# Seven-product feed-forward: a fourth bank for the fifth product, another order of products, decoding in thirds, and weight sums on VectorE

### What does this kernel compute?

```python
def _L0_ffn_ref(x, gate_W_packed, gate_scales, up_W_packed, up_scales, down_W_packed, down_scales):
    BLOCK_SIZE, HIDDEN_SIZE, MLP_DIM = 32, 512, 4096
    ...
    xt = x.reshape(B * S, H)
    Wg = dequant_nvfp4(gate_W_packed, gate_scales)
    Wu = dequant_nvfp4(up_W_packed, up_scales)
    Wd = dequant_nvfp4(down_W_packed, down_scales)
    gate = jnp.einsum('th,nh->tn', xt, Wg)
    up = jnp.einsum('th,nh->tn', xt, Wu)
    gelu = jnp.tanh(0.7978845608028654 * (gate + 0.044715 * gate ** 3)) * gate * 0.5 + gate * 0.5
    inter = gelu * up
    out = jnp.einsum('tn,hn->th', inter, Wd)
    return out.reshape(B, S, H)
x = x + _L0_attn_ref(_layernorm(x, axis=-1), ...)
x = x + _L0_xattn_ref(_layernorm(x, axis=-1), L0_xattn_k, fside_S2_0, ctx_2048, ctx_2048, 8)
x = x + _L0_ffn_ref(_layernorm(x, axis=-1), ...)
```

### What does the change do?

The fifth product goes into pT in all groups but the first, and the fourth waits for bank B in its place. TensorE does the first half of the down product before P2 and not behind it. ScalarE makes the high half of a pair's second hidden block after the next pair's copy of P1. The codes are loaded and decoded by thirds, and the pieces of decoding stand at other places of VectorE's list. The sums of weight blocks move from GpSimd to VectorE. The normalised tokens have two buffers, and the moments of blocks 2 and 3 are taken at the start of the first pair.

```diff
     def load(self, sp, g):
-        sp.wait_ge(self.s_w32, g * THIRDS + W320)
         unit = bass.ds(g, 1)
...
+        for c in range(THIRDS):
+            sp.wait_ge(self.s_w32, (g - 1) * THIRDS + c + 1 + W320)
+            sp.dma_start(self.codes[:, c], self.packed[unit, :, c].rearrange("a p n -> p (a n)")).then_inc(self.s_load[c], 16)
...
+    def sums(self, dve, g, r, c):
...
+        vector.tensor_tensor(s1, a21, a22, ALU.add).then_inc(self.s_s1, 1)
+        dve.wait_ge(self.s_s1, g * 2 + c + 1)
+        vector.tensor_tensor(s2, s1, a11, ALU.subtract).then_inc(self.s_s2, 1)
+        vector.tensor_tensor(a21, a11, a21, ALU.subtract)
+        dve.wait_ge(self.s_s2, g * 2 + c + 1)
+        vector.tensor_tensor(s4, a12, s2, ALU.subtract).then_inc(self.s_sums, 1)
...
-                    for c in range(FIRST_THIRDS):
-                        weights.sums(pool, 0, 0, c, True)
...
                         weights.scaled(0, c)
+                        weights.sums(dve, 0, 0, c)
...
+        xn = [norm.xn, sb("ff_xn_odd", [P, norm.QUARTER, D], F32)]
...
-                    if not last:
-                        for c in GATE_UP:
-                            weights.sums(pool, g + 1, 1 - r, c, False)
...
             @block.tensor
+                    p5_bank, p5_free, p4_free = (pB, (s_c11, p + 1), (s_v, p + 1)) if first else (pT, (s_v, p), (s_c11, p + 1))
...
                     product(g, r, tb, first, pC, S2, T2, s_p6)
                     if start:
                         transposes(0, T4)
-                    else:
+                    if ahead:
+                        prepare(0)
+                    before(0, (0, 1, 2, 3))
+                    if not start:
                         pe.wait_ge(s_c21, p)
...
                     product(g, r, tb, first, pB, A12, B21, s_p2)
...
-                    before(0, (0, 1, 2, 3))
...
-                    pe.wait_ge(s_c11, p + 1)
-                    product(g, r, tb, first, pB, S1, T1, s_p5)
+                    pe.wait_ge(*p5_free)
+                    product(g, r, tb, first, p5_bank, S1, T1, s_p5)
...
-                    pe.wait_ge(s_v, p + 1)
+                    pe.wait_ge(*p4_free)
                     product(g, r, tb, first, pB, A22, T4, s_p4)
...
             @block.scalar
                     nc.scalar.activation(q1[:], pA[:], ACT.Copy).then_inc(s_q1, 1)
+                    if not start:
+                        if not first or tb > 2:
+                            act.wait_ge(s_d1, (p - 2) * BT)
+                        hidden_high(p - 1, tb + 1, 1)
...
+                    if not first and tb == 0:
+                        decoded_hi(act, g, r, DOWN, False)
+                    if not first and not last and tb in (1, 3):
+                        decoded_hi(act, g + 1, 1 - r, tb // 2, False)
...
-                    if not first and not last and tb in DECODED_AT:
-                        decoded_hi(act, g + 1, 1 - r, DECODED_AT[tb], False)
...
-                    hidden_high(p, tb, 1)
...
             @block.vector
+                    if start:
+                        for q in range(2, TB):
+                            moments(q, written)
+                        for q in range(2, TB):
+                            norm.shifts(dve, q)
                     dve.wait_ge(s_q1, p + 1)
                     dve.wait_ge(s_p6, p + 1)
                     sum_of(u2[:], pC, q1[:], s_u2)
...
                         hidden_low(p - 1, tb + 1, 1)
-                    dve.wait_ge(s_p2, p + 1)
-                    sum_of(c_block(0, 0), pB, q1[:], s_c11)
...
+                    if steady and tb == 0:
+                        bits(written, h, 0)
+                    if not first and tb == 0:
+                        decoded_lo(dve, g, r, DOWN)
+                    if steady and tb == 1:
+                        bits(written, h, 1)
+                        values(written)
+                    if steady and tb == 2:
+                        weights.scaled(rh, 1)
+                        weights.sums(dve, h, rh, 1)
+                        bits(written, h, DOWN)
+                    if steady and tb == 3:
+                        decoded_lo(dve, h, rh, 1)
+                    dve.wait_ge(s_p2, p + 1)
+                    sum_of(c_block(0, 0), pB, q1[:], s_c11)
...
-                    sum_of(v[:], pB, u2[:], s_v)
+                    sum_of(v[:], pB if first else pT, u2[:], s_v)
...
                     sum_of(c_block(0, 1), pA, v[:], s_c12)
...
+                    if steady and tb == 0:
+                        values(written)
+                        weights.scaled(rh, 0)
+                        weights.sums(dve, h, rh, 0)
+                    if steady and tb == 1:
+                        decoded_lo(dve, h, rh, 0)
+                    if steady and tb == 3:
+                        values(written)
+                        weights.scaled(rh, DOWN)
                     hidden(p, 0)
...
-                    if first and tb < 2:
-                        moments(tb + 2, written)
-                        norm.shifts(dve, tb + 2)
```

More of the change, by code:

```diff
@@ L836, in __init__ @@
         self.s32 = sb("weight_sums", [P, 2, 2, 3, P], F32)
-        self.s_load, self.s_w32 = sem("unit_loaded"), sem("weights32_ready")
+        self.s_load = [sem(f"third_loaded_{c}") for c in range(THIRDS)]
+        self.s_w32 = sem("weights32_ready")
         self.s_s1, self.s_s2, self.s_sums = sem("weight_sum_1"), sem("weight_sum_2"), sem("weight_sums_ready")
@@ L841, in load @@
     def load(self, sp, g):
-        sp.wait_ge(self.s_w32, g * THIRDS + W320)
         unit = bass.ds(g, 1)
[L845 to L849, removed]
+        for c in range(THIRDS):
+            sp.wait_ge(self.s_w32, (g - 1) * THIRDS + c + 1 + W320)
+            sp.dma_start(self.codes[:, c], self.packed[unit, :, c].rearrange("a p n -> p (a n)")).then_inc(self.s_load[c], 16)
+            sp.dma_start(self.scale[:, c], self.scales[unit, :, c].rearrange("a k n -> k (a n)").unsqueeze(1).to_broadcast(
+                [KS, P // KS, D])).then_inc(self.s_load[c], 16)
     def slot(self, r, c):
@@ L855, in bits @@
     def bits(self, dve, g, c):
-        if c == 0:
-            dve.wait_ge(self.s_load, (g + 1) * 32)
+        dve.wait_ge(self.s_load[c], (g + 1) * 32)
         dve.wait_ge(self.s_w32, g * THIRDS + c + W320)
@@ L876, in scaled @@
                                      ALU.mult).then_inc(self.s_w32, 1)
[L878 to L883, removed]
+    def sums(self, dve, g, r, c):
+        dve.wait_ge(self.s_w32, g * THIRDS + c + 1 + W320)
         a11, a21, a12, a22 = (self.w32[:, self.slot(r, c), :, o * P:(o + 1) * P] for o in range(4))
         s1, s2, s4 = (self.s32[:, c, :, o, :] for o in range(3))
[L886 to L892, removed]
+        vector = self.nc.vector
+        vector.tensor_tensor(s1, a21, a22, ALU.add).then_inc(self.s_s1, 1)
[4 more added lines that the diff above has]
+        vector.tensor_tensor(s4, a12, s2, ALU.subtract).then_inc(self.s_sums, 1)
 class Norm:
@@ L943, in shifts, with normed @@
                                             op0=ALU.mult, op1=ALU.mult).then_inc(self.s_shift, 1)
-    def normed(self, X, n):
-        self.nc.scalar.activation(self.xn[:, n % self.QUARTER, :], X[:, n, :], ACT.Identity,
+    def normed(self, X, n, to=None):
+        to = self.xn if to is None else to
+        self.nc.scalar.activation(to[:, n % self.QUARTER, :], X[:, n, :], ACT.Identity,
                                   bias=self.shift[:, n:n + 1], scale=self.rstd[:, n:n + 1]).then_inc(self.s_xn, 1)
@@ L1209, in feed_forward @@
         STEPS = 2 * THIRDS
-        DECODED_AT = {0: 0, 2: 1, 3: DOWN}
         def over_groups(engine, body):
@@ L1218, in over_groups, with x_operand @@
             body(GROUPS - 1, 1, False, True)
-        def x_operand(k):
-            xn = norm.xn
-            return {B11: xn[:, 0:2, 0:H], B21: xn[:, 0:2, H:2 * H], B22: xn[:, 2:4, H:2 * H], T3: xn[:, 2:4, 0:H],
+        def x_operand(tb, k):
+            n = xn[tb % 2]
+            return {B11: n[:, 0:2, 0:H], B21: n[:, 0:2, H:2 * H], B22: n[:, 2:4, H:2 * H], T3: n[:, 2:4, 0:H],
                     T1: t_sum[:, 0], T2: t_sum[:, 1], T4: t_sum[:, 2]}[k]
@@ L1246, in decoded_hi @@
                 if not first:
-                    act.wait_ge(s_d1, (g - 1) * (TB * BT))
+                    act.wait_ge(s_d1, ((g - 1) * TB + 1) * BT)
                 nc.scalar.activation(d_hi[:, r], weights.w32[:, weights.slot(r, c)], ACT.Copy, scale=D_FACTOR).then_inc(s_whi, 1)
@@ L1286, in x_sums @@
                     pool.wait_ge(norm.s_xn, BT * (q + 1))
-                    b12 = norm.xn[:, 2:4, 0:H]
-                    nc.gpsimd.tensor_tensor(x_operand(T1), b12, x_operand(B11), ALU.subtract).then_inc(s_t1, 1)
-                    nc.gpsimd.tensor_tensor(x_operand(T3), x_operand(B22), b12, ALU.subtract).then_inc(s_t3, 1)
+                    past(pool, s_tr, XOPS * q)
+                    b12 = xn[q % 2][:, 2:4, 0:H]
```

(86 more changed lines are left out.)

### Where does the old version spend its time?

How to read it: one execution, slowest core, us unless ns; L and a number is a source line. 1 busy time by engine, 2 the same in 40 slices (tenths; PEclk the granted TensorE clock), 3 DMA queues, 4 the chain that set the end, 5 groups by cost and what they waited for, 6 DMA issues and landing times.

```text
span 1680.8 us, 28317 instructions
## 1 busy us (share of the span) xinstructions
PE 1463.0 (87%) x10976; PEld 976.3 (58%) x10976; DVE 1397.0 (83%) x2021; ACT 564.9 (34%) x877; POOL 458.1 (27%) x353
## 2 busy tenths in 40 slices
PE   4778888769999766789999999999999999989998
PEld 3556666424444354556666666666676666666665
DVE  5778898659999976688888888888888878888876
ACT  3756677522232033322222222222222222222221
POOL 3546666646566431200100101101101100100100
PEclk9889999979999878899999999999999999999999
DMA  7556743121111000011011011011011011011002
GB/s 243 152 164 193 203 128 101 40 64 44 38 44 38 13 20 19 1 38 39 1 40 38 1 40 38 1 40 38 1 40 38 1 40 38 1 40 38 1 1 101
DMA packets 60274, 90.75 MB, mean 54 GB/s; under 512 B 4916, under 2 KB 38196, under 8 KB 59608
## 3 DMA queue, kind: packets, MB, share of 16 engines
q1 hardware_dynamic: 52720, 69.76, 13.5%
q10 hardware_dynamic: 7400, 18.89, 4.2%
HBM read 61.31 MB, written 27.26 MB: 53 GB/s over the span
## 4 chain that ended last, share of the span: by engine, by line
DVE 35%; PE 14%; issue 9%; ACT 4%; POOL 1%; DVEq 1%; DMA 1%; SPq 0%; POOLq 0%; ACTq 0%
DVE ff_gate_up L1559 7%; DVE residual L1519 5%; DVE ff_gate_up L1538 4%; PE ff_p_down L1356 4%; PE ff_p_c L1338 3%; PE ff_p_b L1338 3%; PE ff_p_a L1338 3%; DVE ff_p_p_p L1559 3%; DVE ctx_transposed L1543 2%; DVE sign_bits L864 2%; DVE ff_w_lo L1263 2%; DVE weights L874 2%; ACT ff_gate_up L1447 2%; ACT ff_p L1465 2%; DVE magnitude_bits L870 2%
## 5 line engine op out<-in xcount | busy, mean ns | idle before, releaser
L1447 ACT ACTIVATE ff_gate_up<-ff_gate_up 128x512 f32<-128x512 f32 x128 | 80.7, 630 | 610.9 <-DVE ff_gate_up L1559 610.9
L1338 PE MATMUL ff_p_b<-norm_t,ff_w_hi 128*128 128x256 f16 x768 | 211.6, 276 | 51.9 <-DVE ff_gate_up L1559 50.1
L887 POOL TENSOR_TENSOR weight_sums<-weights 128x256 f32<-128x256 f32 x32 | 25.4, 795 | 821.9 <-DVE weights L874 821.9
L1338 PE MATMUL ff_p_b<-ctx_transposed,ff_w_hi 128*128 128x256 f16 x768 | 210.7, 274 | 0.0
L1338 PE MATMUL ff_p_b<-norm_t,ff_w_lo 128*128 128x256 f16 x768 | 210.7, 274 | 0.0
L1015 PE MATMUL p_conv<-pairs_hi,toeplitz_halves 128*128 128x512 f16 x640 | 194.8, 382 | 11.7 <-POOL pairs_lo L1034 11.4
L1356 PE MATMUL ff_p_down<-ff_down_hi,norm_t 128*128 128x512 f16 x512 | 195.3, 382 | 1.5 <-DVE ctx_transposed L1543 1.2
L1356 PE MATMUL ff_p_down<-ff_down_lo,norm_t 128*128 128x512 f16 x512 | 195.1, 381 | 0.0
L1356 PE MATMUL ff_p_down<-ff_down_hi,ctx_transposed 128*128 128x512 f16 x512 | 195.0, 381 | 0.0
L344 POOL TENSOR_TENSOR p_lo<-p,p_hi 128x512 f16<-128x512 f32 x128 | 152.8, 1198 | 122.4 <-ACT p_hi L583 122.2
L1519 DVE SCALAR_TENSOR_TENSOR residual<-ff_p_down,residual 128x512 f32<-128x512 f32 x256 | 163.8, 681 | 0.9 <-PE ff_p_down L1356 0.9
(11 more groups left out here) (172 smaller groups left out, 3400.7 us busy)
## 6 DMA issues: line engine op xcount, KB each, us to landing
qk_rows<-qk SPq DMA_DIRECT2D x96, 128.0 KB, 2.0
qk_stacked<-qk_rows SPq DMA_DIRECT2D x64, 192.0 KB, 2.9
codes<-packed SPq DMA_DIRECT2D x16, 768.0 KB
code_scales<-scales SPq DMA_DIRECT2D x16, 768.0 KB
toeplitz_rows<-norm_t ACTq DMA_DIRECT2D x16, 640.0 KB, 5.1
toeplitz_halves<-toeplitz_rows SPq DMA_DIRECT2D x32, 256.0 KB, 3.0
ctx_natural<-ctx_natural_in ACTq DMA_DIRECT2D x8, 512.0 KB, 3.8
ctx_transposed<-ctx_t ACTq DMA_DIRECT2D x4, 1024.0 KB, 6.2
```

Source lines behind the costliest of these rows:

```text
L1338: last = nc.tensor.matmul(bank[:, c, :], w_[:, r, c, e, w, :], x_[:, tb, x, e, :], start=(n == 0), stop=(n == 5))
L1447: nc.scalar.activation(cc[:, n, 0], cc[:, n, 0], ACT.Gelu_apprx_tanh, scale=GU_OUT).then_inc(s_gelu, 1)
```

### How fast was the old version?

| | before |
|---|---|
| median of 3 runs | 1681.83 us (1680.65 to 1687.28) |
| profiled execution: time, span | 1682.67 us, 1680.8 us |
| granted TensorE clock, mean of the span | 0.959 |
| busy, TensorE / VectorE / ScalarE / GpSimd | 87% / 83% / 34% / 27% |
| chain that ended last: VectorE / TensorE / issue / ScalarE | 35% / 14% / 9% / 4% |

### Did it help?

Run time went down by 4.2%.

The changed kernel takes 1614.09 us (median, 1610.86 to 1620.82), the kernel before 1684.55 us in the same comparison: a ratio of 0.9584, 95% interval 0.9537 to 0.963.

What follows compares the result with a forecast made beforehand. The prediction took TensorE to bound the steady feed-forward, 800 us busy plus 15 to 20 of waits, with VectorE below it. From 1682 us it took 40 off the stretch and 5 off the first group: 1637 us, range 1617 to 1660.

Steps and rivals of the forecast that it cites:

- 40 us off a steady stretch of 860: Steady feed-forward: the stretch of 860 us was to fall to about 820, 40 us less.
- 5 off the start: First group: normalised blocks in two buffers give 8 us, less 3 us for the first sums.
- the 42 us that TensorE idled before the fifth product: Steady stretch: TensorE's wait until VectorE empties the third bank; the fourth bank was to remove all 42 us.
- the other cause: Steady stretch: VectorE is late through waits of 63 us for ScalarE's copy and 38 us for the GELU.
- TensorE's floor: Steady stretch: TensorE's busy 800 us stay, plus about 15 to 20 us of waits, giving about 820 us.
- 41 us more for the sums: VectorE, steady stretch: eight sums a group, with hand-overs 3 us a group, add some 41 us.
- some 20 us back from GpSimd's absence: VectorE, steady stretch: sign extraction stays at its lower time once GpSimd's 89 us leave, an estimated 20 us back.
- VectorE would end below TensorE: Steady stretch: VectorE near 760 us plus 20 to 40 of waits, TensorE at 800 plus 15 to 20.
- The prediction's strongest way to the other side: Uneven sums and decoding hold TensorE at every group, start 15 us longer: about 1695 us; slower given 0.04.

### Why was the prediction wrong?

The forecast was 1637 us (1617 to 1660), from 40 us off a steady stretch of 860 and 5 off the start; measured were 1614 us. The direction was right, and the likeliest case was too slow by 23 us. Two errors partly cancel in that: in the profiled executions the steady pairs gave 33 us more than forecast, and the rest, forecast to gain 5 us, lost 7.

**The main cause.** The steady feed-forward was not paced by any engine's work alone but by a loop through VectorE and ScalarE: the hidden product on VectorE, its high half on ScalarE, the copy of P1 behind it in ScalarE's list, and u2 on VectorE, which needs the copy. VectorE stood still there for about 1.15 us in each pair, 63 us of the stretch of 860. Moving the high half behind the copy, alone, took the kernel before from 1684 to 1627 us, 57 of the 70 us; undoing it alone in the changed kernel cost 46 us. The part that carries the gain is thus a few lines moved on an engine that is busy a third of the time.

**TensorE's wait at bank B was a symptom.** The prediction began its sum with the 42 us that TensorE idled before the fifth product (its "third bank" is bank B) and had the fourth bank remove them, "so the 42 us go". The fourth bank alone moved nothing: 1684.04 us, ratio 1.0002 (0.997 to 1.0033), with the same distances from pair to pair, to a hundredth of a us, wherever they repeat at all. With the ScalarE order alone that wait fell from 38.6 to 5.3 us in 800, in the old bank. The prediction did name the other cause, that VectorE is late because it waits for the copy, but did not draw the conclusion that the bank's wait ends where VectorE's ends.

**The term that was mis-sized is TensorE's floor.** The prediction took TensorE's busy 800 us of 860 as work that stays, and 15 to 20 us of waits on top: 820. But a matmul of 256 columns is recorded for 273 ns while the next one starts 109 ns later, so each stall hides the difference of one record. At the fifth product the trace showed 0.79 us of idle time where one matmul started at 1012.55 and the next at 1013.72: 1.17 us for a step that takes 0.216 without a stall, so 0.95 us lost. The last group, which decodes nothing for a next one, comes to 14.35 us a pair in both kernels, and the work of a pair adds up to the same: 84 matmuls of 256 columns 109 ns apart and 24 of 512 columns 216 ns apart are 14.34 us. At that rate the 54.5 pairs of those 860 us (15.78 us each) need 782 us and not 800. The changed kernel runs at 14.54 us a pair, so the same pairs take 792 us: 68 us less, not 40. Over pairs 4 to 63 the measured gain is 73.2 us, and a floor of 59 x 14.35 = 847 us stands 11 us below the 858 that are left. The Trainium skill, Perfetto Trace Analysis, section Identifying the Most-Contended Engine, says that TensorE's busy share is no good measure of its distance from the limit, because matmuls are pipelined. This case's trace agrees, with 800 us recorded as busy for 782 us of work, but not with the page's reason that pipelined instructions look smaller in a trace: here a record, 273 ns, is longer than the 109 ns between two starts.

**VectorE's balance came out nearly as reckoned.** The forecast was 41 us more for the sums and some 20 us back from GpSimd's absence, which makes about 760 us of work. The sums take about 1.5 us a third, 3 us a group; the sign extraction fell from 604 to 421 ns and the like extraction of the magnitude from 513 to 420, together some 22 us over 80 of each. The work of 54.5 pairs is about 746 us in the changed kernel (753 of 800 us, at 14.54 us a pair). Neither the sums nor the extraction moved the time: with the sums back on GpSimd the kernel took 1612.91 us against 1614.09, because TensorE is near its limit and VectorE below it (753 busy of 800 us). That VectorE would end below TensorE was right.

**The start went the other way.** The forecast was 5 us off, from 8 gained in the first group less 3 for the first sums. From the first copy of P1 to that of the fifth pair the changed kernel takes 117.6 us, before 113.0; a kernel with the bank alone, whose first group is that of the kernel before, took 115.2, so up to half of the difference is scatter. The first copy came 0.4 us later, which is less than its scatter: the changed kernel with only the ScalarE order undone had it 5 us later still, so what the first sums cost is not told. The first pair grew from 32.9 to 39.1 us. VectorE now takes the moments of two token blocks (620.70 to 629.02 us) and decodes a third (629.62 to 635.63) before it empties the bank for the fifth product, and TensorE waits for that. The first matmul of that product, before and after:

```profile
621.60 0.28 PE L1338 MATMUL ff_p_b<-norm_t,ff_w_hi 128*128 128x256 f16 x1 [1.30 <-DVE ff_gate_up L1559]
```

```profile
636.37 0.39 PE L1333 MATMUL ff_p_b<-norm_t,ff_w_hi 128*128 128x256 f16 x1 [14.78 <-DVE ff_gate_up L1562]
```

TensorE works 5.2 of the 20 us from 620 to 640 where it worked 13.7, and its mean granted clock there was 0.59, most of it at the lower of its two levels (1.2 GHz), against 0.90. The second pair gets 5 us back (29.1 to 24.2), the third loses 3. The prediction's strongest way to the other side, a start 15 us longer through moments and sums, thus had a stall of that size right (from the moments and the decoding, not the sums) and not what is made up behind it. How much each of the first group's edits gives or takes was not run apart.

**What the other parts give.** With the ScalarE order and the bank put into the kernel before, it took 1621.88 us; the full change takes another 8 us off, with intervals that overlap. In the profiled executions the steady pairs differ by more (880.5 and 858.1 us), but the one of the smaller change was the slowest run of its kernel. Two differences are in its rows: the distance from a group's third copy of P1 to its fourth goes from 15.6 to 14.35 us and the GELU waits from 37.6 us to 9.7, which fits decoding standing where VectorE waited; and TensorE's pauses before the first product of every second group, where the loop turns and the profile names nothing that was waited for, are 14.0 us of 800 in the one and 8.0 in the other. What shortened these pauses, and how much the order of decoding and the down product before P2 give, stays open. The bank is what makes the new order possible: taken out of the changed kernel alone, it cost 167 us (1780.97 us, 97 over the kernel before), with TensorE waiting 99 us of 800 for c11 and VectorE 84 us for the fifth product in turn.

### What carries over to other kernels?

When two engines both show waits, follow the loop that they form: the wait that sets the pace is the one whose removal alone moves the time, and a bank or buffer at another engine's wait may be a symptom until it is tried alone. Look at the order inside the list of the least busy engine in that loop; a copy that could have run early but stood behind an operation that waits for VectorE was worth 57 us here. Take an engine's floor from a stretch without stalls (the last group's 14.35 us a pair), not from its busy time. Compare single profiled executions only with their kernels' medians beside them. And do not judge a part of a change by what it does alone: the bank was worth nothing in the old order and 167 us in the new.

### What did the runs show of the hardware?

TensorE's records overlap: 273 ns long, 109 ns apart in an unbroken run, so the busy time of a stretch with stalls is too high, here by about 18 of 800 us.

VectorE's bit operations are slower while GpSimd works: 603 ns a sign extraction in the mean with the sums on GpSimd, 421 ns without, the same operation in the same order of decoding. The mean is of two sizes. With the sums on GpSimd the extractions that overlap one of its sums in time, about a third of them, take 943 to 953 ns each, all others 420; in the kernel before it is the same. The Trainium skill, SBUF — State Buffer, section Who interferes with whom, names a port pair that the two engines lock for whole instructions, and this kind of operation (tensor_scalar) among those that can take it. The trace agrees in that an extraction is either slowed by more than half a microsecond or not at all; the lock itself no row shows.
